# A limit of three weight-block loads in flight on SyncE's DMA queue

### What is the reference?

```python
def ln(x): return (x - x.mean(-1)) / sqrt(x.var(-1) + 1e-5)

def attn(x):                       # 16 heads of 64, causal, S = 2048
    q, k, v = split(x @ W_w.T + W_b, 3)
    a = q @ k.T / sqrt(1024.) + rpb[j - i + S - 1]      # masked above the diagonal
    o = softmax(a) @ v
    return ln(x + o @ proj_w.T + proj_b) * ln_g + ln_b

def weight_quant(w):               # three levels, with the mean over the whole matrix
    scale = 1.0 / clip(mean(abs(w)), 1e-5)
    return clip(round(w * scale), -1.0, 1.0) / scale

def ffn(x):                        # w_gate, w_up: 4096 x 1024; w_down: 1024 x 4096
    g = silu(act_quant(x) @ weight_quant(w_gate).T)
    u = act_quant(x) @ weight_quant(w_up).T
    return act_quant(g * u) @ weight_quant(w_down).T

x = x + ln(attn(ln(x)))
x = x + ln(ffn(ln(x)))
```

### What was edited?

For units 18 to 191, SyncE waits before it issues the load of unit u until the load of unit u - 3 has landed, beside the wait for the buffer. So at most three block loads are outstanding. Loads of units 0 to 17 and all other transfers are as they were.

```diff
+IN_FLIGHT = 3
...
+        def block_landed(E, u):
+            E.wait_ge(l_ch[SLOT[u]], 16 * TURN[u])
+
...
                 elif 4 <= SLOT[u] < 12:
                     E.wait_ge(v_xn, NT)
                     E.wait_ge(t_v, NT)
+                if u >= U_EARLY:
+                    block_landed(E, u - IN_FLIGHT)
                 E.dma_start(out=held(u), in_=AP((wgT, wuT, wdT)[mat].tensor, at, [[step, 128], [1, 1024]])
                             ).then_inc(l_ch[SLOT[u]], 16)
```

### What does the profiler show before the change?

The page is one execution under the profiler, slowest core; times in us unless marked ns, Lnnn a source line. Parts: engine busy times, 40 slices in busy tenths (PEclk is TensorE's granted clock), DMA queues, the critical chain, the costliest instruction groups (busy, mean ns, idle before and its releaser), DMA issues.

```text
span 1276.0 us, 26773 instructions; the slowest of 8 cores (1256.9 to 1276.0 us)
## 1 busy us (share of the span) xinstructions
PE 1174.3 (92%) x9298; PEld 572.6 (45%) x9350; DVE 745.7 (58%) x1138; ACT 593.2 (46%) x775; POOL 235.1 (18%) x354
## 2 busy tenths in 40 slices
PE   1999889898999998999999999999999999999985
PEld 0444445454555554444444444444444444444432
DVE  3565557586564562757657656755765675566431
ACT  1473768788888887731331333133133223323320
POOL 4331010111112111201211210221121022112101
PEclk9999999999999999999999999999999999999997
DMA  9999999998888997134656556465555645555564
GB/s 204 276 315 186 307 285 340 282 308 232 237 270 248 271 297 258 46 97 125 140 140 165 126 140 189 124 150 140 158 132 134 188 124 152 146 157 132 118 171 117
DMA packets 202978, 243.32 MB, mean 191 GB/s; under 512 B 92496, under 2 KB 166352, under 8 KB 202848
## 3 DMA queue, kind: packets, MB, share of 16 engines
q1 hardware_dynamic: 196272, 222.41, 60.5%
q0 software_dynamic: 5520, 14.99, 6.9%
q10 hardware_dynamic: 1056, 4.19, 1.0%
HBM read 212.38 MB, written 16.91 MB: 180 GB/s over the span
## 4 chain that ended last, share of the span: by engine, by line
PE 85%; DMA 5%; issue 4%; DVE 3%; ACT 2%; SPq 0%; POOL 0%; DVEq 0%; ACTq 0%; POOLq 0%
PE ps_g L766 16%; PE ps_u L769 16%; PE ps_dn L798 16%; PE ring L650 8%; PE ps_o L703 5%; PE ps_den L706 5%; PE ring L679 5%; PE ring L689 5%; DMA x_sb<-x 4%; PE ps_pj L732 3%; PE ps_v L632 2%; PE ps_sm L650 1%; ACT p_sb L1172 1%; DMA wd_sb<-wd_q 1%; ACT gu_i L1226 1%
## 5 line engine op out<-in xcount | busy, mean ns | idle before, releaser
L1172 ACT ACTIVATE p_sb<-ring 128x1024 bf16<-128x1024 f32 (+1 forms) x320 | 263.2, 915 | 73.3 <-PE ring L689 57.4
L766 PE MATMUL ps_g<-wg_sb,xq_fm 128*128 128x512 fp8e4 x1024 | 241.9, 379 | 2.6 <-DVE gu L981 2.4
L769 PE MATMUL ps_u<-wu_sb,xq_fm 128*128 128x512 fp8e4 x1024 | 241.9, 379 | 0.0
L1220 ACT ACTIVATE g_act<-ps_g,rsg 128x512 bf16<-128x512 f32 x128 | 87.0, 681 | 297.4 <-PE ps_u L769 295.4
L798 PE MATMUL ps_dn<-wd_sb,gq_fm 128*128 128x512 fp8e4 x960 | 221.9, 379 | 1.3 <-ACT ob L1237 1.3
L981 DVE TENSOR_TENSOR gu<-g_act,ps_u 128x512 f32<-128x512 bf16 x128 | 87.6, 684 | 205.4 <-ACT g_act L1220 205.2
L706 PE MATMUL ps_den<-p_sb,ones_bf 64*64 64x512 bf16 (+3 forms) x1280 | 185.6, 354 | 10.4 <-issue 8.9
L703 PE MATMUL ps_o<-p_sb,v_sb 64*64 64x512 bf16 (+3 forms) x1280 | 186.3, 355 | 9.7 <-issue 5.7
L766 PEld LDWEIGHTS ps_g<-wg_sb,xq_fm 128*128 128x128 bf16 x1024 | 99.9, 98 | 123.9 <-issue 4.6
L769 PEld LDWEIGHTS ps_u<-wu_sb,xq_fm 128*128 128x128 bf16 x1024 | 100.2, 98 | 120.8
L798 PEld LDWEIGHTS ps_dn<-wd_sb,gq_fm 128*128 128x128 bf16 x960 | 93.9, 98 | 114.8 <-issue 1.7
(11 more groups left out here) (134 smaller groups left out, 1214.7 us busy)
## 6 DMA issues: line engine op xcount, KB each, us to landing
wd_sb<-wd_q SPq DMA_DIRECT2D x126, 512.0 KB, 4.4
chunk<-wuT SPq DMA_DIRECT2D x44, 512.0 KB, 6.4
chunk<-wdT SPq DMA_DIRECT2D x40, 512.0 KB, 5.6
chunk<-wgT SPq DMA_DIRECT2D x32, 512.0 KB, 13.1
chunk_more<-wdT SPq DMA_DIRECT2D x24, 512.0 KB, 22.0
chunk_more<-wuT SPq DMA_DIRECT2D x20, 512.0 KB, 20.3
x_sb<-x SPq DMA_DIRECT2D x16, 512.0 KB, 13.1
chunk_q<-wgT SPq DMA_DIRECT2D x16, 512.0 KB, 15.3
```

What stands on the lines that cost most here:

```text
L766: E.matmul(ps_g[k % 2][:], xq_fm[:, t % 2, kc, :], wg_sb[:, kc, k * 512:(k + 1) * 512], start=(kc == 0), stop=(kc == 7))
L769: mm = E.matmul(ps_u[k % 2][:], xq_fm[:, t % 2, kc, :], wu_sb[:, kc, k * 512:(k + 1) * 512], start=(kc == 0), stop=(kc == 7))
L1172: E.activation(p_sb[:, gg % 4, :, 0:n], ring[RING[("scores", gg)]][:, :, 0:n], AF.Exp, scale=1.0).then_inc(a_exp, 1)
L1220: E.activation(g_act[:, k % 2, :], ps_g[k % 2][:], AF.Silu, scale=rsg[:, t:t + 1]).then_inc(a_silu, 1)
```

### How fast was the old version?

| | |
|---|---|
| time, median of 3 runs | 1275.92 us (1273.3 to 1455.01) |
| profiled execution, its own time | 1277.57 us |
| span of the slowest core (core 2) | 1276.0 us |
| spans of the 8 cores | 1256.9 to 1276.0 us |
| granted TensorE clock of the dies | 0.986 and 0.987 |
| busy over the span | PE 1174.3 us (92%), DVE 745.7 (58%), ACT 593.2 (46%), POOL 235.1 (18%) |
| DMA | 243.32 MB, mean 191 GB/s |

### What was predicted before the run?

The prediction took TensorE to bound the kernel, with the weight stream beside it. The sums' 15 us loss fitted into 17.6 us of slack, and shorter issue gaps gave 1 us: 1275.9 - 1 = 1275 us, range 1263 to 1290 us.

### Faster or slower?

Slower: a run takes 2.0% more time than it did.

| | before | after |
|---|---|---|
| time, median of 5 runs | 1274.97 us | 1306.81 us |
| ratio, 95% interval | | 1.0202 (1.0153 to 1.0251) |
| span of the slowest core | 1276.0 us (core 2) | 1301.2 us (core 4) |
| mean of the eight cores' spans | 1267.4 us | 1293.4 us |
| busy PE, DVE | 1174.3, 745.7 us | 1169.3, 741.1 us |

What follows compares the result with a forecast made beforehand.

Steps and rivals of the forecast that it cites:

- slack: VectorE's idle time before the first projection's sum, with three weight units left: 17.6 us that a later stream could use up.
- The new wait: SyncE's wait on the load of unit u - 3: acts on units 18 to 123, already implied from about 124.
- The 78 sums: VectorE's sums on units 18 to 95: 2.13 us per block in place of 1.94, losing 15 us within the slack.
- The 6.4 us: Time a block took to land where four buffers already limit the queue; taken as the landing time with three in flight.
- The loss is that of the sums alone: Weight stream: the wait acts on units 18 to 123, but only the sums up to unit 95 were priced, at 15 us.
- What the stream loses is only what the wait costs it: Weight stream beside attention: the only loss counted was the wait's 15 us in the sums, costing the end nothing.
- The issue gaps: TensorE's waits for instructions, 27.8 us in four rows: a quarter, 7 us, could go, but 1 us was counted.
- The way to a slower end: Sums: landings of 7.5 us, 2.5 us per block, lose 44 us, +26 us after slack, 1302 us; over 2% slower: 0.07.

### Why was the prediction wrong?

The prediction was 1275 us (1263 to 1290), no change; measured were 1306.81 us against 1274.97 us, a ratio of 1.0202 and so 2.0% slower. **The main cause: with three loads in flight the stream of weight blocks cannot keep its pace, ends 44.4 us later than before (mean core), and so overruns its slack of 20.7 us; VectorE does its last units late, and TensorE stands still for 36.4 us in the slowest core at the second projection. The first gate matmul of the FFN starts 23.7 us later (44.4 - 20.7), the whole FFN with it, and the cores end 25.9 us later.** With the limit raised from three to six, all else the same, the kernel took 0.9952 (0.9912 to 0.9992) of the time before: the depth is the cause, not the wait itself. The other 2.2 us (25.9 - 23.7) arise in the FFN, which begins at a lower granted clock behind the hole in TensorE's work (8 tenths in the 18th slice); no run separates them.

Point by point:

- **The new wait binds only from unit 18 to 123, since behind that four buffers imply it: right.** From block 123 to 159 the stream took 99.1 us after the change and 98.8 before. From unit 18 to 27 it binds but costs nothing: block 27 landed 5.9 us late, block 28, which waits for the first stage, only 0.3.
- **The 78 sums lose 15 us, with a landing of 6.4 us and so 2.13 us per block in place of 1.94: right in mechanism, near in size.** The loss was 17.8 us, all of it in the 67 steps from block 28 to 95: 2.21 us per block in place of 1.95. The 6.4 us were the median of a row that mixes 32 loads behind four buffers with 12 from the deep queue of the sums, and a pace follows the mean, not the median. With three in flight the median landing in the sums was 6.0 us and the mean 6.8, and 6.8 / 3 = 2.3; that 6.4 lies between the two is luck. The DMA engines, busy for all of this stretch before at 305 GB/s, were busy 92% at 254 GB/s.
- **The loss is that of the sums alone: this step failed first.** The prediction named units 18 to 123 as those that the wait acts on, and then priced only those to 95; units 96 to 123 stood at nothing. From block 95 to 123 the change lost 16.2 us more (65.2 us in place of 49.0). Before, blocks 96 to 111 landed 1.5 us apart (24.0 us for 16), faster than the 1.95 us of the sums, because they were already under way: the 16 completions of one block, one from each DMA engine, were 11.4 us apart (median in the sums, mean core), so the faster engines had fetched their parts of later blocks ahead. When block 95 landed, 53 of these completions were in for later blocks, the worth of 3.3 blocks. With three in flight the completions of a block are 2.1 us apart, and there is no such lead (0.0 blocks) to spend when the buffers go from twelve to four. What the lead is worth shows in the kernel with the limit on the sums alone: it reached block 95 without a lead (0.0 blocks), had no limit behind it, and still lost 5.5 us to block 123. The limit on the rounding pass alone, which also leaves no lead at block 95, lost 11.7 us in this stretch. The other 4.5 of the 16.2 us are not explained.
- **What the stream loses is only what the wait costs it: this step was missing a collision.** Attention does not slow down with the stream. ScalarE issues the 4 MB load of the rounded up weights by attention's progress. Before, it went out at 476 to 497 us, on every core at least 2 us behind the landing of block 188 (478.8 us on the mean core). After the change it went out at 470 to 485 us, while that block lands at 523.2. So this load fell among the last blocks, took 32.7% of the DMA engines' time from 470 to 510 us, and blocks landed in 8.1 us in place of 5.7. The stretch from block 159 to 188 took 84.9 us in place of 75.1. With this one load issued behind the last block, the limit of three kept, the stretch took 74.5 us, and the kernel 1.0105 of the time before in place of 1.0224 on the same chip: this collision is about 15 of the 29 us lost there. The Trainium skill, page "DMA: Bandwidth & Descriptors", section "Queues, rings and completion order", says that each DMA engine takes turns between the queues that have work for it; by that rule a second busy queue takes from the first, and the trace agrees (50.1% of the engines' time for SyncE's queue and 32.7% for ScalarE's, against 78.2% for SyncE's where the load was out of the way).
- **The slack is 17.6 us: undersized, and of little weight.** That was VectorE's idle time before the first projection's sum on one core. Counted at the FFN's first gate matmul it was 20.7 us on the mean core: this stood 50.7 us behind block 188 before, and stands 30.0 us behind it in every kernel in which the stream sets it. Losses of 18 us fit in it, losses of 44 do not.
- **The issue gaps give back at most some us: TensorE did get ahead, and it was worth nothing.** Its third mean matmul (group 170 of 320) ran at 335.7 us in place of 347.8 on the mean core. On core 2, 130 to 330 us, its waits for issue sum to 14.2 us after (3.9 + 3.7 + 3.1 + 3.1 + 0.4) and 22.7 before (5.7 + 4.7 + 4.7 + 4.3 + 3.3), which covers 8.5 of the 14.6 us by which that core was ahead at this matmul; the rest was not traced. It then waited for VectorE. Being ahead also sent the up weights' load out earlier, but a kernel that issued this load 20 groups later, still among the last blocks, was no faster (1.0167 of the time before, 1.0081 to 1.0252).
- **The way to a slower end is a landing of 7.5 us: near in number by luck.** It gave 1302 us, with a loss of 44 us in the sums alone. The sums lost 18 us; the medians of the landings on the slowest core were 5.6 to 6.6 us, tile by tile, from 100 to 530 us, and their mean in the sums 6.8 us. The other 26 of the 44.4 us came in the stretches left out of the sum.

The parts add up on the mean core: 0.3 us to block 28, 17.8 to block 95, 16.2 to 123, 0.3 to 159, 9.8 to 188, in all 44.4; less 20.7 of slack, 23.7 us at the gate. They are not independent: with the limit on the sums alone the kernel took 1.0138 of the time before (block 188 late by 36.3 us, 14.0 of it around the up weights' load, beyond the limit's reach), with the limit on the rounding alone 1.0015 (late by 20.4 us, just the slack). Only together do they reach 1.02. How the slack is shared decides what each is worth.

### What carries over to other kernels?

A stream that runs beside the critical path is a clock of its own: add its losses over every stretch up to its last deadline, not only over the stretch with the obvious one, and subtract the slack once, at the point where the two paths meet. Then list the transfers that are issued by the other path's progress: when the stream is late, they land in the middle of it. A wait on something else can also forgive a loss, as the wait for the first stage did for block 27. For the depth of a queue, divide the mean landing time by the number in flight: three at 6.8 us give a block each 2.3 us (2.21 measured), six at 12.0 us one each 2.0 us (1.94 measured, the pace of before).

### What did the runs show of the hardware?

With about ten 512 KB loads in flight a block took about 20 us to land at 305 GB/s, with six 10 to 12 us at 302 GB/s, with three about 6 us at 254 GB/s: in the sums, depth beyond six bought no pace, only waiting (and the lead of 3.3 blocks told above). In the deep queue the 16 DMA engines drifted apart by 11.4 us on one block, with six in flight by 4.7, with three by 2.1 (medians in the sums, mean core). The Trainium skill, page "DMA: Bandwidth & Descriptors", section "Why a DMA increments its semaphore by 16 and not by 1", says that only the full 16 tell that all data has landed; the 11.4 us between the first and the last of the 16 show here how long a partial count can stand.
